# Six of a group's sixteen small key-sum transfers move from the sync queue to GpSimd

## The edit

For 31 of the 32 groups the four transfers of the low half's columns and the two of its last rows are issued by GpSimd, into semaphores of their own, right after its bias addition in the group's first period; the sync queue issues the ten transfers of the high half. In the last group the sync queue still issues all sixteen. Whoever reads KV now waits for both semaphores.

```diff
--- before.py
+++ after.py
@@ -184,6 +184,7 @@
         squared_v, multiplied, o_taken_v, z_taken_v = sem("squared_v"), sem("multiplied"), sem("o_taken_v"), sem("z_taken_v")
         kv_made, kv_taken = sem("kv_made"), sem("kv_taken")
         kv_loaded = [sem("kv_loaded0"), sem("kv_loaded1")]
+        kv_low_loaded = [sem("kv_low_loaded0"), sem("kv_low_loaded1")]
         stack_loaded = [[sem(f"stack{i}{h}") for h in range(2)] for i in range(2)]
         att_stored = sem("att_stored")
 
@@ -198,7 +199,7 @@
         dve = Count(sem("dve"))
 
         QUADS = PERIODS * JC
-        STACK, KV_LOADS = 10 * 16, 16 * 16
+        STACK, KV_HIGH, KV_LOW = 10 * 16, 10 * 16, 6 * 16
 
 
         LATE = PERIODS - LEAD
@@ -217,6 +218,12 @@
                 engine.wait_ge(by_vector, p - LATE + 1)
             else:
                 engine.wait_ge(by_scalar, p + 1)
+
+        def wait_kv(engine, g):
+
+            last = g == PERIODS // 2 - 1
+            engine.wait_ge(kv_loaded[g % 2], (g // 2 + 1) * KV_HIGH + last * KV_LOW)
+            engine.wait_ge(kv_low_loaded[g % 2], (g // 2 + 1 - last) * KV_LOW)
 
         def group(p):
 
@@ -252,7 +259,7 @@
                     mm = pe.matmul(pO[h * HD:(h + 1) * HD, :], VX[p // 2 % 2][:, j, h, 0:HD],
                                    root[:, q % RING, h * HALF:(h + 1) * HALF], start=j == 0, stop=False)
                 if j == JC - 1:
-                    pe.wait_ge(kv_loaded[p // 2 % 2], (p // 4 + 1) * KV_LOADS)
+                    wait_kv(pe, p // 2)
                     mm = linear(p, pO, 0, HD)
                 mm.then_inc(v_summed, 1)
 
@@ -811,8 +818,7 @@
 
                 v.wait_ge(kv_made, p // 2 + 1)
                 if p:
-                    g = p // 2 - 1
-                    v.wait_ge(kv_loaded[g % 2], (g // 2 + 1) * KV_LOADS)
+                    wait_kv(v, p // 2 - 1)
                 m, hi, lo = pM[b][:, 0:2 * HW], kvh[:, :], kvl[:, :]
                 v.wait_ge(dve.sem, dve.up(v.tensor_scalar(hi, m, -1.0, None, ALU.mult)))
                 v.scalar_tensor_tensor(out=lo, in0=m, scalar=-1.0, in1=hi, op0=ALU.mult, op1=ALU.subtract).then_inc(kv_taken, 1)
@@ -841,7 +847,7 @@
             def spread_kv():
 
                 i = (PERIODS // 2 - 1) % 2
-                v.wait_ge(kv_loaded[i], PERIODS // 4 * KV_LOADS)
+                wait_kv(v, PERIODS // 2 - 1)
                 v.tensor_copy(kv1[:, :, :], KV[i][:, :, HD:HW].to_broadcast([ROWS, G4, HD])).then_inc(kv_spread, 1)
 
             def reduce_flag():
@@ -1114,6 +1120,17 @@
                 g.wait_ge(after, 1)
                 g.partition_all_reduce(dst, top[:, col:col + 1], P, bass.bass_isa.ReduceOp.max).then_inc(shared, 1)
 
+            def pass_kv_low(p):
+
+                i = p // 2 % 2
+                if p >= 4:
+                    g.wait_ge(summed_up, (p - 2) * JC)
+                g.wait_ge(kv_taken, p // 2 + 1)
+                for h in range(G4):
+                    g.dma_start(KV[i][HD:2 * HD, h, :], kvl[h * HD:(h + 1) * HD, 0:HW]).then_inc(kv_low_loaded[i], 16)
+                for r in (1, 3):
+                    g.dma_start(KV[i][3 * HD + r:3 * HD + r + 1, :, :], kvl[0:P:HD, HW:2 * HW]).then_inc(kv_low_loaded[i], 16)
+
             everywhere(scale[:, 0:1], 0, summed_w["q"])
             everywhere(scale[:, 1:2], 1, summed_w["k"])
             everywhere(scale[:, 2:3], 2, largest["v"])
@@ -1129,8 +1146,12 @@
                 if n >= LEAD + F_LAG:
                     g.wait_ge(featT_made[0], n + 1)
                     add_bias(n - LEAD - F_LAG)
+                if (n - LEAD) % 2 == 0:
+                    pass_kv_low(n - LEAD)
             for m in F_ORDER[NT - LEAD - F_LAG:]:
                 add_bias(m)
+                if m < NT - LEAD and (m + F_LAG) % 2 == 0 and m + F_LAG < PERIODS - 2:
+                    pass_kv_low(m + F_LAG)
                 if m == NT - LEAD + 1:
                     g.wait_ge(flag_reduced, 1)
                     g.partition_all_reduce(flag_all[:, 1:2], flag_all[:, 0:1], P, bass.bass_isa.ReduceOp.max).then_inc(flag_shared, 1)
@@ -1187,10 +1208,11 @@
                 if p >= 4:
                     sy.wait_ge(summed_up, (p - 2) * JC)
                 sy.wait_ge(kv_taken, p // 2 + 1)
-                for r, m in enumerate((kvh, kvl, kvh)):
-                    for h in range(G4):
+                with_low = p == PERIODS - 2
+                for r, m in ((0, kvh), (1, kvl), (2, kvh)):
+                    for h in range(G4 if m is kvh or with_low else 0):
                         sy.dma_start(KV[i][r * HD:(r + 1) * HD, h, :], m[h * HD:(h + 1) * HD, 0:HW]).then_inc(kv_loaded[i], 16)
-                for r, m in enumerate((kvh, kvl, kvh, kvl)):
+                for r, m in ((0, kvh), (2, kvh), (1, kvl), (3, kvl))[:4 if with_low else 2]:
                     sy.dma_start(KV[i][3 * HD + r:3 * HD + r + 1, :, :], m[0:P:HD, HW:2 * HW]).then_inc(kv_loaded[i], 16)
 
             def store_xT(n):
```

## What the kernel has to compute

```python
x = L0_attn_x                       # 8 x 1024 x 512
xn = _layernorm(x, axis=-1)
x = x + _L0_attn_ref(xn, Wq, Wk, Wv, Wo) + _L0_ffn_ref(xn, kernel, bias, a, b)
...
diff_sq = jnp.maximum(q_norm_sq + k_norm_sq - 2.0 * qk, 0.0)
denom = jnp.maximum((1.0 - CURV * q_norm_sq) * (1.0 - CURV * k_norm_sq), 1e-06)
cosh_arg = jnp.maximum(1.0 + 2.0 * CURV * diff_sq / denom, 1.0)
distance = jnp.where(cosh_arg > 1.0, jnp.arccosh(jnp.maximum(cosh_arg, 1.0 + 1e-12)), 0.0)
attn = jax.nn.softmax(-distance, axis=-1)
out = jnp.einsum('bhnm,bhmd->bhnd', attn, v)
```

## The kernel as it stood

| | us |
|---|---|
| time, median of 3 (range) | 2296.81 (2295.22 to 2297.49) |
| time of the profiled execution | 2304.41 |
| its span, first to last instruction | 2302.6 |
| TensorE busy | 2188.5 (95%) |
| VectorE busy | 2083.3 (90%) |
| ScalarE busy | 2074.9 (90%) |
| GpSimd busy | 324.1 (14%) |
| mean of the 512 clamps on VectorE (L903) | 1.270 |

### Profiler output for the unedited kernel

The page is one execution under the profiler, slowest core; times in us unless marked ns, Lnnn a source line. Parts: engine busy times, 40 slices in busy tenths (PEclk is TensorE's granted clock), DMA queues, the critical chain, the costliest instruction groups (busy, mean ns, idle before and its releaser), DMA issues.

```text
span 2302.6 us, 45880 instructions
## 1 busy us (share of the span) xinstructions
PE 2188.5 (95%) x17416; PEld 863.9 (38%) x17416; DVE 2083.3 (90%) x2798; ACT 2074.9 (90%) x1907; POOL 324.1 (14%) x199
## 2 busy tenths in 40 slices
PE   6889889999999999999999999999999999989897
PEld 3433333444344343444333433333333334333232
DVE  6789889999999999999998999999899999889897
ACT  4499999999999999999999998999999999989893
POOL 0010001111111111111111111111111111111021
PEclk9999999999999999999999999999999999999999
DMA  5544325554345553544555453555434555354342
GB/s 183 174 115 111 103 79 156 151 157 137 113 140 159 158 158 113 165 129 130 169 151 164 112 143 120 162 150 166 127 109 143 155 150 147 111 160 127 102 145 89
DMA packets 373400, 318.62 MB, mean 138 GB/s; under 512 B 83085, under 2 KB 296221, under 8 KB 373177
## 3 DMA queue, kind: packets, MB, share of 16 engines
q1 hardware_dynamic: 372680, 314.06, 47.2%
q0 software_dynamic: 496, 1.60, 0.2%
HBM read 176.55 MB, written 138.13 MB: 137 GB/s over the span
## 4 chain that ended last, share of the span: by engine, by line
PE 56%; ACT 19%; DVE 12%; issue 10%; SPq 1%; DMA 1%; DVEq 0%; ACTq 0%; POOL 0%
PE pM L320 21%; PE pU L240 12%; PE pO L252 12%; ACT root L565 8%; ACT root L571 8%; PE pZ L268 6%; DVE root L908 3%; DVE root L903 2%; PE pM L310 2%; ACT qk L592 2%; PE pM L293 1%; DVE kx L779 1%; PE pM L296 1%; DVE xn L737 1%; ACT o_s L577 0%
## 5 line engine op out<-in xcount | busy, mean ns | idle before, releaser
L565 ACT ACTIVATE root<-pU 128x1024 f32<-128x1024 f32 x1008 | 1017.3, 1038 | 87.2 <-PE pU L240 83.2
L571 ACT ACTIVATE root<-root 128x2048 f32<-128x2048 f32 x512 | 988.4, 1931 | 54.3 <-DVE root L903 54.3
L903 DVE TENSOR_SCALAR root<-root 128x2048 f32<-128x2048 f32 (+1 forms) x512 | 650.5, 1270 | 71.6 <-ACT root L565 71.6
L240 PE MATMUL pU<-QS,KS 100*128 100x512 f16 x2048 | 614.3, 382 | 35.7 <-ACT root L565 27.4
L908 DVE TENSOR_TENSOR root<-root 128x2048 f32<-128x2048 f32 x256 | 582.9, 2277 | 2.1 <-ACT root L571 2.0
L252 PE MATMUL pO<-root,VX 128*32 128x512 f32 x4096 | 501.5, 604 | 7.4 <-DVE o_s L893 4.5
L1076 POOL TENSOR_TENSOR sqr<-qk 128x512 f32<-128x512 f32 x112 | 206.4, 1843 | 1143.9 <-ACT qk L592 1057.9
L240 PEld LDWEIGHTS pU<-QS,KS 100*128 100x128 f16 x2048 | 177.1, 98 | 377.0 <-issue 143.3
L268 PE MATMUL pZ<-root,ones 128*32 128x512 f32 x2048 | 268.6, 596 | 16.6 <-DVE root L908 16.6
L252 PEld LDWEIGHTS pO<-root,VX 128*32 128x32 f32 x4096 | 104.8, 109 | 278.3 <-issue 196.4
L320 PE MATMUL pM<-Wqh,xT 128*128 128x512 f16 x512 | 172.9, 383 | 12.1 <-DVE xT L742 7.4
(11 more groups left out here) (188 smaller groups left out, 2219.1 us busy)
## 6 DMA issues: line engine op xcount, KB each, us to landing
v_d<-v_o SPq DMA_DIRECT2D x64, 264.0 KB, 2.1
k_d<-kx SPq DMA_DIRECT2D x64, 264.0 KB, 2.1
KT<-k_d SPq DMA_DIRECT2D x64, 264.0 KB
VX<-v_d SPq DMA_DIRECT2D x64, 264.0 KB
xts<-in_x SPq DMA_DIRECT2D x32, 512.0 KB, 4.7
xT_d<-xT SPq DMA_DIRECT2D x64, 256.0 KB, 2.0
QS<-qh_d SPq DMA_DIRECT2D x128, 128.0 KB
KS<-kh_d SPq DMA_DIRECT2D x128, 128.0 KB
```

The lines of the kernel that those rows point to most:

```text
L240: mm = pe.matmul(pU[:, col:col + HALF], KS[i][:, h, j * P:(j + 1) * P], QS[i][:, h, half * HALF:(half + 1) * HALF], start=True, stop=True)
L565: act.activation(root[:, q % RING, cols], pU[:, cols], ACT.Square).then_inc(squared, 1)
L571: act.activation(root[:, q % RING, :], root[:, q % RING, :], ACT.Sqrt).then_inc(rooted, 1)
L903: v.tensor_scalar(root[:, q % RING, cols], root[:, q % RING, cols], CS * CS, CS * CS, ALU.max, ALU.subtract).then_inc(clamped, 1)
```

## On the chip

New time over old: 0.9962, so close to no change.

The changed kernel takes 2289.71 us (median of 7 runs, 2287.45 to 2291.72), the kernel before 2296.81 us (7 runs, 2295.02 to 2301.99): ratio 0.9962, 95% interval 0.9952 to 0.9972, faster by 0.28 to 0.48%.

The account below looks back on a forecast made before the run. The prediction took TensorE, busy for 95% of the span, to set the pace. The sync queue's saving and GpSimd's added issues were both off the path, summing to 0 us: 2297 us, range 2290 to 2307.

Parts of the forecast that it names:

- TensorE never waits for a key-sum transfer: In the group read near 1160 us, KV transfers end at 1161.35 and TensorE's weight load from KV starts at 1164.25.
- the mid-kernel groups gain nothing: Between 1150 and 1166 us the chain of waits holds only TensorE's matmuls, so the change saves 0 us.
- about 4.7 us leave the sync queue in each group: Six issues leave the sync queue: 3.62 us for four larger ones, about 1.0 us for two rows, in 31 groups.
- the saving is off the path because no engine waits for the next stack: The next group's stack begins to load about 4.7 us earlier, but no engine waits for it: 0 us saved.
- GpSimd's issues cost nothing: Six issues in GpSimd's idle stretch end at 1154.9; the last lands by 1159.7, 4.5 us before it is needed.
- the strongest way to slower: GpSimd's issues stretch one VectorE clamp per group by 0.8 us, 25 us at most; half hidden, 2309 us; slower 0.25.
- the sum: The saving in the sync queue and the added GpSimd issues, both off the path, total 0 us.

## Looking back

### Why the prediction was wrong

**The main cause.** Most of the gain comes from one place near the end. In group 29 of 32 the store and reload of the attention denominators z stand in the sync queue behind sixteen key-sum transfers and the loads of the next stack, and VectorE stands still until z is back: 5.33 us before the change, 0.91 us with it. Over eight kernels the wait goes with who issues that group's six low transfers: 3.79 to 5.33 us (2294.05 to 2296.81 us in all) when the sync queue does, 0.35 to 1.09 us (2289.71 to 2290.39 us) when GpSimd does. With those six transfers alone moved to GpSimd the kernel took 2290.08 us (ratio 0.9973, interval 0.9963 to 0.9983; the whole change has 0.9962); with every other group's moved and these left, 2294.75 us (0.9985, 0.9973 to 0.9996).

- *That TensorE never waits for a key-sum transfer, and that the mid-kernel groups gain nothing:* the first is right, the second is not excluded. The weight load from KV kept its 0.30 us gap in the group that was read. Moving the transfers of all groups but this one brought 0.15% (0.04 to 0.27%), but so did kernels that moved none and only added instructions to TensorE's program (0.12 and 0.14%).
- *That about 4.7 us leave the sync queue in each group:* about right. In the mid-kernel group that was read, the next load is issued 4.1 us sooner after the first transfer (7.0 us instead of 11.1).
- *That the saving is off the path because no engine waits for the next stack:* this is the step that failed. It asked only who waits for the transfers and for the loads just behind them, in one group at 1150 us. Further down the same queue stand a store and a load of z, and there the queue was late. From the end of VectorE's copy of z to the start of the reciprocal it took 11.5 us before (2125.08 to 2136.62) and 6.5 us after (2115.36 to 2121.84): 1.6 against 0.5 us until the store was issued, 6.5 against 3.6 us until the load was, 3.4 against 2.4 us until the data were there (that last step is not the change's: in the other six kernels it takes 1.6 to 1.8 us whoever issues). The page of before gave a hint: the sync queue and the transfers hold 1% each of the chain that ended last, 31 and 27 us, and 21.1 and 9.9 us of these lie between 2100 and 2150 us, none in the stretch that was read.
- *That GpSimd's issues cost nothing:* right as far as the traces show. They took 0.50 us (the four larger) and 0.58 us (the two rows) each where 0.55 was foreseen, landed after 1.6 and 2.1 us and not 3.5 to 4.8 us, and the clamps on VectorE kept their mean (1269 against 1270 ns), so the strongest way to slower did not come about.
- *The range:* 2290 to 2307 us missed 2289.71 us by 0.29 us, because the sum was 0 where this place gives several us (6.8 us by the medians with its transfers alone moved). No way to faster was named, though faster had a chance of 0.19, and the way to slower that was named came to 2309 us, outside the range.

**The rival that fell.** The change also adds 64 instructions to TensorE's program, and four stalls of 1.6 to 1.7 us in the key sums vanish from its trace. That looked like the whole gain, and was not: with those instructions alone the kernel took 2294.82 us, with the transfers moved and no instruction added 2290.39 us, and with the change and 48 further instructions, which put five such stalls into its trace, 2290.25 us. The kernel with group 29's transfers alone moved has four of them (1.21 to 1.51 us), and took 2290.08 us.

**What stays open.** The three kernels that left group 29 to the sync queue and changed something else are 2 to 3 us faster than the kernel before (ratios 0.9985 to 0.9988, each interval ending just below 1). Two of them have lost the stalls, the third (every other group's transfers moved) has four of 1.36 to 1.47 us. In their profiled executions the time from group 29's key sums to group 30's is 1.2 to 3.3 us shorter than before the change, so a part may lie there; no run tells where these 2 to 3 us come from. In the same stretch TensorE's granted clock stood at half for 6.8 us before the change and for 3.4 us after it; no run shows whether that follows from VectorE's wait.

Why the store of z landed later before the change was not tried apart, but the eight traces bear on it. With all sixteen transfers on the sync queue the store was issued 2.6 to 2.7 us after the last load of the stack, and the load of z, which waits for it, 6.0 to 6.9 us after the store; with ten, 4.5 to 5.7 and 3.6 to 5.0 us. The two add up to 8.6 to 9.6 us in all eight kernels, as if the store came through only behind the loads ahead of it, whenever it was issued. In the Trainium skill, "DMA: Bandwidth & Descriptors", section "Queues, rings and completion order", descriptors are consumed in ring order on each DMA engine, though a later one may finish its write before an earlier one. The traces agree as far as these sums go; no run changed the loads alone.

### What to carry to other kernels

A queue that issues in order is on the path wherever anything behind it in the program is waited for, so follow the whole queue, not only the transfers that are moved, and not in one stretch alone: read who waits for each kind of transfer on it, and look at the longest single wait (5.33 us, once) as well as at the sums. When two differences stand in the traces, run each alone before the larger one is believed: here four vanished stalls of 7 us together explained little, and one wait most of the gain.

### What the runs showed of the hardware

TensorE can stand still for its next block of instructions in a burst of very short ones. The key sums issue 128 matmuls that start about 9 ns apart, and in the trace of before TensorE stood still four times for 1.63 to 1.74 us in them, always at a place that is a multiple of 256 records from the others. At 1218.62 us it went on 2.6 us after the fetch of an instruction block had begun (1216.02 us in the instruction queue's packets). In all 21 such stalls of the kept traces (1.21 to 1.74 us) it went on 2.3 to 2.9 us after the start and 1.2 to 1.5 us after the end of a packet of 16,384 bytes. Adding 30 instructions at the head of the program removed all four and made one new one; adding 48 to the changed kernel made five. The Trainium skill, "Runtime: NRT & Kernel Launch", section "Instruction fetch mechanics", says that instructions arrive in blocks of 16 KiB, 256 instructions, and that the cost of crossing a border is mostly hidden. The trace agrees with the blocks, and at these borders, inside the bursts, the cost was not hidden. What it is worth in time stays open, as said above.

The closer a small store was issued behind larger loads, the later it landed: 8 KB of z took 6.5 us where the last load of the stack had been issued 2.7 us before it, and 3.6 us where that was 5.6 us before.
